# The LayerNorm tail of a fused perceiver block: broadcast row by DMA, three tiles' last sum on TensorE

## The diff under test

The `bcast` rows are stored to DRAM by ScalarE's queue (4 DMAs), and, once the stores have landed, 6 DMAs of the same queue load them back, each row repeated over 32 partitions, as one 128x1024 f32 tile for each of tiles 2 to 7. All ten stand in ScalarE's program between the scaling of gamma and the first sum of squares. `gated` reads these tiles from SBUF in place of PSUM; tiles 0 and 1 still use TensorE. The factor 0.5 is gone from the spread matrix, so that zscale and the epsilon are doubled and quadrupled instead. For tiles 2, 4 and 6 ScalarE makes a diagonal of the reciprocal deviation, TensorE multiplies it with `t_c` into the banks that hold x2 + beta, and ScalarE copies both banks out; VectorE's `finish` is left out for them.

```diff
@@ -145,6 +145,10 @@
         x_back, gate_back = back[:, :, 0:D], back[:, :, D:2 * D]
         t_junk = take(D, R_WQ)
         t_c = [take(D, R_WQ + (1 + i) * D) for i in range(2)]
+        t_b = {t: take(D, R_WKV + (t - 2) * D) for t in range(2, 6)}
+        t_b.update({t: take(D, R_WQ + (t - 3) * D) for t in range(6, G)})
+        t_diag = take(P, R_WQ + 5 * D)
+        ON_PE = (2, 4, 6)
         t_gamma = take(D, R_BC)
         t_beta = take(D, R_BC + D)
 
@@ -159,6 +163,7 @@
         mvz = shaped(take(2 * G), g=G, c=2)
         zscale = take(G)
         zshift = take(G)
+        zdouble = take(G)
         mv8 = shaped(take(2 * G), g=G, c=2)
         veps8 = take(G)
         rs8 = take(G)
@@ -205,6 +210,7 @@
 
 
         x2_d = nc.dram_tensor("x2_spill", [G, P, D], F32, kind="Internal").ap()
+        b_d = nc.dram_tensor("b_spill", [NB, D], F32, kind="Internal").ap()
         gate_d = nc.dram_tensor("gate_spill", [G, P, D], F32, kind="Internal").ap()
 
         def bank(i, cols=BANK):
@@ -285,6 +291,8 @@
         zshift_ready = sem("zshift_ready")
         passed_dve, passed_pe = sem("passed_dve"), sem("passed_pe")
         out_done = sem("out_done")
+        b_stored, tb_in = sem("b_stored"), {t: sem(f"tail_b{t}") for t in range(2, G)}
+        diag_ready, summed_full, copied = sem("diag_ready"), sem("summed_full"), sem("copied")
 
         block = ctx.enter_context(nc.Block())
 
@@ -312,6 +320,13 @@
 
             assert q in STREAMED_Q
             return AGG - 1 + step * len(STREAMED_Q) + STREAMED_Q.index(q) + 1
+
+        def finished(engine, t):
+
+            if t in ON_PE:
+                engine.wait_ge(copied, 2 * ON_PE.index(t) + 2)
+            else:
+                engine.wait_ge(fin_ready, 2 * sum(u not in ON_PE for u in range(t + 1)))
 
         def piece_source(q):
 
@@ -441,7 +456,7 @@
             for t in range(4, G):
                 bring_back(t)
             for t in range(G):
-                sp.wait_ge(fin_ready, 2 * t + 2)
+                finished(sp, t)
                 sp.dma_start(out_t[t, :, :], x_back[:, t, :]).then_inc(out_done, 16)
             sp.wait_ge(out_done, 16 * G)
 
@@ -533,15 +548,15 @@
             then(nc.gpsimd.memset(spread, 0.0))
             for j in range(NJ):
                 then(ones_where_zero(spread.rearrange("p g (q s) -> p g q s", q=BT), -32 * j,
-                                     [[-BT, G], [-1, BT], [0, SQ]], 0.5))
+                                     [[-BT, G], [-1, BT], [0, SQ]]))
             pool.wait_ge(gate_stored, 16 * G)
             nc.gpsimd.memset(bcast, 0.0).then_inc(bzero, 1)
 
             for t in range(G):
                 pool.wait_ge(ssd_ready, t + 1)
                 if t >= 2:
-                    pool.wait_ge(fin_ready, 2 * t - 2)
-                then(nc.gpsimd.tensor_scalar(t_ssd[t % 2], t_ssd[t % 2], D * FFN_EPS, None, ALU.add))
+                    finished(pool, t - 2)
+                then(nc.gpsimd.tensor_scalar(t_ssd[t % 2], t_ssd[t % 2], 4 * D * FFN_EPS, None, ALU.add))
                 power_of(t_rs[t % 2], t_ssd[t % 2], power).then_inc(rs_done, 1)
 
 
@@ -726,7 +741,15 @@
 
             act.wait_ge(tail_in, 32)
             nc.scalar.activation(t_gamma, t_gamma, ACT.Copy, scale=float(D) ** 0.5).then_inc(gamma_ready, 1)
-            for t in range(G):
+            act.wait_ge(bc_ready, 1)
+            for j in range(NJ):
+                act.dma_start(b_d[:, j * W4:(j + 1) * W4], bcast[32 * j:32 * j + 32, j, :]).then_inc(b_stored, 16)
+            act.wait_ge(b_stored, 16 * NJ)
+            act.wait_ge(g_read, 2 * G + 2)
+            for t in range(2, G):
+                act.dma_start(t_b[t], b_d[BT * t:BT * t + BT, None, :].broadcast_to([BT, SQ, D])).then_inc(tb_in[t], 16)
+
+            def squares(t):
                 act.wait_ge(nm_ready, t + 1)
                 if t:
                     act.wait_ge(ssd_ready, t)
@@ -734,6 +757,25 @@
                     act.wait_ge(rs_done, t - 1)
                 nc.scalar.activation(t_junk, gate_back[:, t, :], ACT.Square, bias=t_nm[t % 2],
                                      accum_out=t_ssd[t % 2]).then_inc(ssd_ready, 1)
+
+            def scaled(t):
+
+                act.wait_ge(rs_done, t + 1)
+                if t != ON_PE[0]:
+                    act.wait_ge(summed_full, 2 * ON_PE.index(t))
+                nc.scalar.activation(t_diag, ident, ACT.Copy, scale=t_rs[t % 2]).then_inc(diag_ready, 1)
+
+            def copied_out(t):
+                for n in range(2):
+                    act.wait_ge(summed_full, 2 * ON_PE.index(t) + n + 1)
+                    copy(x_back[:, t, n * BANK:(n + 1) * BANK], bank((0, 6)[t % 2] + n)).then_inc(copied, 1)
+
+            for t in range(G):
+                if t - 1 in ON_PE:
+                    scaled(t - 1)
+                squares(t)
+                if t - 1 in ON_PE:
+                    copied_out(t - 1)
 
 
         @block.vector
@@ -1066,6 +1108,7 @@
                 dve.wait_ge(slot_used, used_to(step, PIECES - 1))
                 then(tt(th, bank(6)[:, 0:W4], thb, ALU.add))
             nc.vector.tensor_copy(tn, th).then_inc(tn_ready, 1)
+            then(ts(zdouble, zscale, 2.0, None, ALU.mult))
 
 
             dve.wait_ge(bc_full, 1)
@@ -1081,16 +1124,19 @@
                 h = slice(n * BANK, (n + 1) * BANK)
                 if n == 0:
                     dve.wait_ge(gate_in[t], 16) if t < G - 1 else dve.wait_ge(tanh_ready, G)
-                dve.wait_ge(bb_full, 2 * t + n + 1)
-                stt(gate_back[:, t, h], gate_back[:, t, h], 1.0, bank(2 + 2 * (t % 2) + n), ALU.add, ALU.mult)\
-                    .then_inc(bb_read, 1)
+                if t < 2:
+                    dve.wait_ge(bb_full, 2 * t + n + 1)
+                elif n == 0:
+                    dve.wait_ge(tb_in[t], 16)
+                stt(gate_back[:, t, h], gate_back[:, t, h], 1.0, bank(2 + 2 * t + n) if t < 2 else t_b[t][:, h],
+                    ALU.add, ALU.mult).then_inc(bb_read, 1)
 
             def summed(t):
                 dve.wait_ge(x2_in[t], 16)
                 dve.wait_ge(bb_read, 2 * t + 2)
                 if t >= 2:
                     dve.wait_ge(nm_ready, t - 1)
-                stt(gate_back[:, t, :], x_back[:, t, :], zscale[:, t:t + 1], gate_back[:, t, :], ALU.mult, ALU.add,
+                stt(gate_back[:, t, :], x_back[:, t, :], zdouble[:, t:t + 1], gate_back[:, t, :], ALU.mult, ALU.add,
                     accum_out=t_sum[t % 2]).then_inc(sum_ready, 1)
 
             def minus_mean(t):
@@ -1103,16 +1149,18 @@
             def centred(t):
                 dve.wait_ge(nm_ready, t + 1)
                 if t >= 2:
-                    dve.wait_ge(fin_ready, 2 * t - 2)
+                    finished(dve, t - 2)
                 stt(t_c[t % 2], gate_back[:, t, :], t_nm[t % 2], t_gamma, ALU.add, ALU.mult).then_inc(c_ready, 1)
 
             def finish(t):
 
+                if t in ON_PE:
+                    return
                 dve.wait_ge(rs_done, t + 1)
                 dve.wait_ge(c_ready, t + 1)
                 for n in range(2):
                     h = slice(n * BANK, (n + 1) * BANK)
-                    dve.wait_ge(xb_full, 2 * t + n + 1)
+                    dve.wait_ge(xb_full, 2 * sum(u not in ON_PE for u in range(t)) + n + 1)
                     stt(x_back[:, t, h], t_c[t % 2][:, h], t_rs[t % 2], bank((0, 6)[t % 2] + n), ALU.mult, ALU.add)\
                         .then_inc(fin_ready, 1)
 
@@ -1486,21 +1534,28 @@
             pe.wait_ge(b_free, B.n)
             def broadcast(t):
                 for n in range(2):
-                    if t >= 2:
-                        pe.wait_ge(bb_read, 2 * t - 3 + n)
-                    nc.tensor.matmul(bank(2 + 2 * (t % 2) + n), spread[:, t, :],
+                    nc.tensor.matmul(bank(2 + 2 * t + n), spread[:, t, :],
                                      bcast.rearrange("p j n -> p (j n)")[:, n * BANK:(n + 1) * BANK],
                                      start=True, stop=True).then_inc(bb_full, 1)
 
             def skipped(t):
                 pe.wait_ge(x2_in[t], 16)
+                if t >= 2:
+                    finished(pe, t - 2)
                 for n in range(2):
                     h = slice(n * BANK, (n + 1) * BANK)
-                    if t >= 2:
-                        pe.wait_ge(fin_ready, 2 * t - 3 + n)
                     to = bank((0, 6)[t % 2] + n)
                     nc.tensor.matmul(to, ident, x_back[:, t, h], start=True, stop=False)
-                    nc.tensor.matmul(to, ident, t_beta[:, h], start=False, stop=True).then_inc(xb_full, 1)
+                    last = nc.tensor.matmul(to, ident, t_beta[:, h], start=False, stop=(t not in ON_PE))
+                    if t not in ON_PE:
+                        last.then_inc(xb_full, 1)
+
+            def finish_on_pe(t):
+                pe.wait_ge(diag_ready, ON_PE.index(t) + 1)
+                pe.wait_ge(c_ready, t + 1)
+                for n in range(2):
```

(6 more changed lines are left out.)

## The program it belongs to

```python
broadcast = (thought @ bc_w + bc_b)[:, None, :]      # one row for each of the 32 batches
gate = sigmoid(z @ gate_w + gate_b)
out = z + gate * broadcast                           # z = layernorm(x2), the block's input x2 normed
y = (out - mean(out)) * rsqrt(var(out) + 1e-6) * out_gamma + out_beta
x = x2 + y
```

## Where the time went without the edit

| | us |
|---|---|
| median of 3 runs | 702.58 |
| lowest, highest | 697.99, 704.61 |
| the profiled execution's own time | 703.83 |
| its span in the trace | 702.0 |
| TensorE busy in the span | 670.9 |
| VectorE busy | 280.8 |
| ScalarE busy | 102.6 |
| GpSimd busy | 77.7 |

### Profiler output for the unedited kernel

The page is one execution under the profiler, slowest core; times in us unless marked ns, Lnnn a source line. Parts: engine busy times, 40 slices in busy tenths (PEclk is TensorE's granted clock), DMA queues, the critical chain, the costliest instruction groups (busy, mean ns, idle before and its releaser), DMA issues. The chain is left out here.

```text
span 702.0 us, 11867 instructions
## 1 busy us (share of the span) xinstructions
PE 670.9 (96%) x5242; PEld 311.0 (44%) x5242; DVE 280.8 (40%) x585; ACT 102.6 (15%) x165; POOL 77.7 (11%) x93
## 2 busy tenths in 40 slices
PE   6999998999999999999998998999999999999996
PEld 2444445554555555455555432443442343243342
DVE  1622315610486755675558530111111102010697
ACT  2312101222331000000001020101101201010222
POOL 3000200000002022221232000000000000040122
PEclk9999999999999999999999998999999999999999
DMA  8970030005346103121036999899999998999943
GB/s 340 420 250 30 0 121 3 1 0 209 154 176 244 61 30 121 60 77 73 31 122 257 344 375 388 346 353 354 393 385 356 367 324 314 403 374 394 405 185 133
DMA packets 27267, 157.50 MB, mean 224 GB/s; under 512 B 3568, under 2 KB 4560, under 8 KB 13648
## 3 DMA queue, kind: packets, MB, share of 16 engines
q1 hardware_dynamic: 24336, 147.73, 54.8%
q10 hardware_dynamic: 2880, 9.01, 3.4%
HBM read 144.67 MB, written 12.06 MB: 223 GB/s over the span
## 5 line engine op out<-in xcount | busy, mean ns | idle before, releaser
L1161 PE MATMUL ps<-mem 128*128 128x512 f32 x448 | 199.9, 601 | 6.2 <-DMA mem<-in_WkT_dram 6.2
L1351 PE MATMUL ps<-mem 128*32 128x512 f32 x1024 | 132.3, 598 | 1.7 <-ACT mem L553 1.7
L1161 PEld LDWEIGHTS ps<-mem 128*128 128x128 f32 x448 | 84.1, 192 | 105.7 <-issue 102.2
L1195 PE MATMUL ps<-mem 128*128 128x512 f32 x256 | 111.8, 595 | 0.0
L553 ACT ACTIVATE mem<-ps 128x512 f32<-128x512 f32 (+1 forms) x91 | 52.6, 583 | 386.8 <-PE ps L1147 247.9
L1195 PEld LDWEIGHTS ps<-mem 128*128 128x128 f32 x256 | 48.1, 190 | 59.1 <-issue 59.0
L1454 PE MATMUL ps<-mem 128*32 128x512 f32 x512 | 65.9, 608 | 4.4 <-DMA mem<-in_L_ffn_d_w_dram 4.3
L1466 PE MATMUL ps<-mem 128*32 128x256 f32 x1024 | 65.6, 381 | 4.3 <-DMA mem<-in_L_ffn_d_w_dram 4.3
L1027 DVE TENSOR_TENSOR mem<-ps,mem 128x512 f32<-128x512 f32 x16 | 11.1, 691 | 146.3 <-PE ps L1351 146.3
L481 POOL TENSOR_TENSOR mem<-mem 128x1 f32<-128x1 f32 (+3 forms) x26 | 18.8, 725 | 395.8 <-DVE mem L1000 198.4
L1351 PEld LDWEIGHTS ps<-mem 128*32 128x32 f32 x1024 | 32.9, 111 | 51.0 <-issue 38.8
(11 more groups left out here) (143 smaller groups left out, 453.9 us busy)
## 6 DMA issues: line engine op xcount, KB each, us to landing
mem<-in_L_ffn_d_w_dram SPq DMA_DIRECT2D x86, 1024.0 KB, 7.5
mem<-in_x_dram SPq DMA_DIRECT2D x2, 2048.0 KB, 19.7
mem<-in_xT_dram SPq DMA_DIRECT2D x2, 2048.0 KB, 24.9
mem<-in_WqT_dram SPq DMA_DIRECT2D x4, 1024.0 KB, 24.5
mem<-in_WoT_dram SPq DMA_DIRECT2D x2, 2048.0 KB, 7.2
mem<-in_L_ffn_gate_w_dram SPq DMA_DIRECT2D x1, 4096.0 KB, 18.1
mem<-in_x_dram SPq DMA_DIRECT2D x8, 512.0 KB, 3.5
mem<-in_L_ffn_agg_w_dram SPq DMA_DIRECT2D x4, 1024.0 KB, 8.1
```

The lines of the kernel that those rows point to most:

```text
L1161: last = nc.tensor.matmul(dst, l, r, start=(k == 0), stop=(k == len(lhsTs) - 1))
L1195: last = nc.tensor.matmul(bank(p % 3), wqT[:, c // 2, k, (c % 2) * P:(c % 2 + 1) * P], xcT[g][:, k, :], start=(k == 0), stop=(k == KD - 1))
L1351: last = nc.tensor.matmul(bank(4 + n)[r, :], zT[:, k, r], gw[:, k, n * BANK:(n + 1) * BANK], start=(k == 0), stop=(k == KD - 1))
```

## A guess before measuring

VectorE was taken to set the pace at 5.16 us a turn, TensorE's matmuls filling nearly the same time. The span of 702.6 plus 6.3 for the late first row minus 2 gave 707 us, range 701.5 to 713.

## Timing with the edit

Change in run time: +2.9%.

The changed kernel takes 723.89 us (median of 6 runs, 719.69 to 727.34) against 703.81 us before (6 runs, 697.99 to 704.84): 1.0293 times as long, 95% interval 1.0243 to 1.0342. The range of 701.5 to 713 us does not hold it. The profiled execution took 723.67 us, its span is 721.9 us, 19.9 us more than before.

What follows compares the result with a forecast made beforehand.

Steps and rivals of the forecast that it cites:

- steady part: VectorE's turns over the last 50 us: fewer `finish` and cheaper `gated`, net of the end, about 2 us gained.
- The direction, and that the first row would be late: Start of the tail: tile 2's row at 669.7 instead of 663.36, 6.3 us late; slower by over 1% had chance 0.24.
- The sizes of the two transfers: ScalarE's queue before tile 2: 3.5 us for the small stores, 5 us for the first load, some 1.7 us for issuing.
- The later rows arrive faster than they are used: Row loads after tile 2's: said to arrive faster than VectorE uses them, a steady turn lasting 5.16 us.
- Two `finish` groups (last sums) taken off VectorE are worth 2.6 us: VectorE's turns: `finish` takes 1.32 us; dropping it for tiles 2 and 4 gains 2.6 us, for tile 6 nothing.
- `gated` (the gated product) is cheaper from SBUF: VectorE, six tiles: about 0.60 us a half against 0.68, about 0.6 us in all, likely seen only in part.
- TensorE is unloaded, and the diagonal route costs 1 us at the end: Tiles from the third on drop TensorE's spreading matmuls; tile 6's diagonal route ends behind tile 7's `finish`, estimated 1 us.

## Afterwards

### Why the prediction was wrong

It forecast 707 us, from a first row 6.3 us late and a steady part 2 us faster. The change took 723.9 us, 20.1 us more than the kernel before. **The main cause is the broadcast row by DMA: it puts two transfers in series ahead of tile 2, on DMA engines that are already full, and each load runs on only 4 of the 16 engines, so that VectorE stood 15.2 us before tile 2 and waited again for later rows.** With the DMA part alone (every last sum back on VectorE) the kernel took 719.0 us, 17.4 us over the kernel before run beside it; with the diagonal part alone (every row spread by TensorE as before) 710.6 us, 9.0 us over. The two do not add: with the diagonal part alone TensorE still spreads the rows of tiles 2 to 7, which the change takes off it, and VectorE waited 5.1 us for those matmuls.

1. *The direction, and that the first row would be late.* Right. VectorE has no slack there: its 15.2 us of waiting for tile 2 appear in full in the time to that tile, 24.94 us after `bcast` is done in place of 9.72.

2. *The sizes of the two transfers.* This is the term that was mis-sized. It took 1.7 us for issuing, 3.5 us for the stores and 5 us for the first load, 10.2 us. They took 20.2 us: 7.1 us from the first store to the first load and 13.1 us from there to the first use. They also began 1.1 us sooner than assumed, at the start of gamma's scaling and not at its end (4.7 us after `bcast` in place of 5.8), so the row was 6.3 + 10.0 - 1.1 = 15.2 us late. The DMA engines moved 413 GB/s with a share of 1.03 while the stores were on their way. With SyncE's 4 MB of later loads held back, the same stores and load took 5.7 and 7.6 us, so 6.9 of the 20.2 us are competition with these. The price of 5 us lay below the prediction's own row, 7.3 us for a 512 KB store under load, and below what SyncE's 512 KB loads took to land in that stretch of the kernel before:

```profile
mem<-x_spill SPq DMA_DIRECT2D x8, 512.0 KB, 15.6
...
mem<-gate_spill SPq DMA_DIRECT2D x7, 512.0 KB, 14.6
```

The prediction had also priced a load of 4 rows by 32 repeats like any other 512 KB. Nearly alone on the engines such loads moved 100 GB/s at a DMA share of 0.26; with each row stored twice, and 8 rows to a load, 205 GB/s at 0.54; stored four times, with 16 rows to a load, 244 GB/s at 1.03. The Trainium skill, page DMA: Bandwidth & Descriptors, section "Why a DMA increments its semaphore by 16 and not by 1", says that a DMA runs on the largest number of engines up to 16 that divides the slowest dimension of both patterns, so 4 here; the three shares agree with it.

3. *"The later rows arrive faster than they are used".* Wrong, and for the same reason: rows came 6.2 us apart, while VectorE had used one every 5.16 us before. From tile 2 to tile 7 the change took 29.87 us where the kernel before took 25.82 and where 23.2 us were measured with 8 rows to a load. Part of the difference, 1.12 us, is a wait that follows from the first sum of squares: it stood behind the ten issues, as the prediction said, but began at 679.02 us, 1.6 us after the row was there, and not in its shadow.

4. *Two `finish` groups (last sums) taken off VectorE are worth 2.6 us.* The mechanism is right, and it was hidden. With 8 rows to a load two tiles took VectorE 9.03 us, against 10.32 before, and from tile 2 to tile 7 it gained 2.6 us. With the slow rows it gained nothing: 29.87 us with three sums moved, 29.84 us with none.

5. *`gated` (the gated product) is cheaper from SBUF.* Wrong: half a tile took 0.69 us from SBUF, 0.68 us from PSUM, and the next instruction began 0.60 us after its start in both. The prediction had set such a distance between starts, 0.60 us, against a duration, 0.68 us.

6. *TensorE is unloaded, and the diagonal route costs 1 us at the end.* In the change the end grew by 1.8 us. ScalarE's last copy ended 1.2 us behind VectorE's last sum (717.51 against 716.28 us), which is near the forecast. What the forecast left out is that SyncE stores the tiles in order: tile 7's store waits for tile 6's copies, two stores stand at the end in place of one, and from the last computing instruction to the end it was 4.4 us in place of 3.0. It also read the route as a delay of one tile and not as a loop. `skipped(t)`, with which TensorE puts x2 + beta into the banks, waits for both copies of tile t-2, so matmuls, diagonal and copies follow each other, 9.60 us for two tiles where VectorE needs 9.03. The slow rows hid this in the change: TensorE stood 2.60 us before tile 7's `skipped`. With 8 rows to a load TensorE set the end, and the stretch behind tile 7's first instruction grew from 12.8 to 16.7 us, more than the 2.6 us gained before it. Two rounds of the longer loop are 1.1 us of that; by an estimate the other 2.8 us come from TensorE's slow start after the wait for the row, with `skipped(2)` at 6.24 us and `skipped(3)` at 3.44 us.

Mending one transfer did not mend the kernel. With 8 or 16 rows to a load it took 716.7 us (one run) and 717.5 us, 15 to 16 us over the kernel before. The stores, two and four times larger, took back part of what the load gained (9.0 + 7.9 and 11.3 + 7.9 us in place of 7.1 + 13.1), so that VectorE still stood 11.9 and 14.2 us before tile 2, and the end grew. With SyncE's loads held back the first row came 7 us sooner, but the kernel took 730.2 us: rows and held loads then shared the engines at 289 GB/s, of which the rows had 41, and VectorE waited 27.6 us for rows in all. With both changes, two copies and the loads held back, it took 719.1 us. What no run here tried is issuing the stores ahead of gamma's scaling, for which 4.7 us pass (652.46 to 657.19), or loads on 16 engines without larger stores.

### What to carry to other kernels

A value moved through DRAM instead of through TensorE costs two transfers in series, each priced by what else is in the DMA queues at that moment. Read the DMA share of exactly that stretch first: at 1.03 the two transfers took 20.2 us here, and 13.3 us with 4 MB of other loads held back. Look at the outermost dimension of a broadcast load, too, since 4 rows by 32 repeats moved a quarter of what the engines moved elsewhere (100 against 413 GB/s). And when work is shifted to an engine whose next step waits for its result, add up the whole loop over the tiles until it closes, and compare that with the turn of the engine relieved.

### What the runs showed of the hardware

- Repeated rows ran slower per engine only once all 16 engines read them: 16 rows by 8 repeats, 4 KB each, moved 244 GB/s with the engines busy all the time (15 GB/s for each), where SyncE's loads of distinct rows moved 413 GB/s (26 for each). The loads on 4 and on 8 engines moved some 25 GB/s for each (100 / 4 and 205 / 8). Why is open.
- Issuing was held up: with 4 engines six loads of 512 KB kept ScalarE's queue for 14.7 us, one issue alone for 7.5 us, with 8 or 16 engines 3.8 and 4.2 us. ScalarE's first sum of squares stands behind that in its program.
- The wait cooled TensorE. Its last matmul before it began at about 664 us; in 672 to 677 us the granted clock was 0.50 of full speed, that is 1.2 of 2.4 GHz, and the first pair of matmuls took 2.05 us, a pair from 686.15 us on 1.02 us:

```profile
682.82 2.05 PE L1548 MATMUL ps<-mem 128*128 128x512 f32 x2 [18.48 <-DVE mem L1164]
...
686.15 1.02 PE L1548 MATMUL ps<-mem 128*128 128x512 f32 x2
```
